# Two attention layers on 8 cores: the first pairs' w rows placed by engines, early q and k copies, second-layer weights loaded later, two inversions per pair, and another order at a layer's end

## The chip, the cores and the metric

One Trainium2 chip, all 8 cores, one image on each core, no exchange between them. The metric is the device time in microseconds of the slowest core; the time shown is the median of three runs. A profile records one more execution, on every core; its page and most of its rows here are of the slowest core, core 7.

## The reference, cut to what matters

```python
# x: (8, 32, 32, 192), one image per core; 12 heads of 16 channels
def layer(x, qkv_w, qkv_b, proj_w, proj_b, rel_pos_h, rel_pos_w):
    q, k, v = heads_of(_gn(x) @ qkv_w + qkv_b)       # second layer: qkv_w.T plus lora_A.T @ lora_B.T / 4
    attn = einsum('bqc,bkc->bqk', q * 16 ** -0.5, k)
    rel_h = einsum('bhwc,hkc->bhwk', r_q, Rh)        # Rh[i, j] = rel_pos_h[i - j + 31]
    rel_w = einsum('bhwc,wkc->bhwk', r_q, Rw)
    attn = softmax(attn + rel_h[..., :, None] + rel_w[..., None, :])
    return x + (attn @ v) @ proj_w + proj_b
x = layer(x, L0...)
x = layer(x, L1...)
```

`_gn` is a group norm over 32 groups without scale. The scores of one head are 1024 x 1024.

## The kernel before, in words

The five engines each run a program written out by hand; semaphores alone order them against each other. A layer goes through these stages.

**Norm and q, k.** VectorE takes moments, TensorE averages them (L491, L497), and q and k are made as float32r products of split operands (L513). ScalarE writes the high part (L697) and VectorE the low part (L815) of q into `q_both` and of k into `late`.

**Relative positions.** 16 units of TensorE work (L548), first eight for h, then eight for w, four lines each. A line is one product with a table of 128 columns, and a float32 product is two records in the trace. Each unit fills one PSUM bank; ScalarE copies it to the high part (L702), VectorE subtracts for the low part (L821). The h parts lie in `probs_ring`, the w parts in `split`.

**Values.** Four units (L559) make v; VectorE adds the bias (L832, `v_taken`).

**Attention.** Heads go in six pairs of two, 0 to 5; pair p has its operands in `q[p % 2]` and `k[p % 2]`, 128 rows in which stand q's high and low parts, the w rows (32 to 95), q again and the h rows (from 112). A pair has 8 steps (48 in a layer, n in the code). Score unit m (two for a step, one for each head, L566) fills one of three score buffers, ScalarE takes the exponential (L727) into a ring of three (`P_RING`), and the value products of a step (L576) are 4 products of 32 columns, written to the four column blocks of `acc`. `AHEAD` sets how many score units follow each step's values: 3, 2, 3, 0, after 4 at the start. Score unit 16p is the first of pair p and waits for all of its operands (L631). From key tile 2 on a unit takes a copy of q that VectorE makes (`spread`, L839, 3 copies a pair). At a pair's end VectorE divides by the sums (`normalise`, L841): transpose, 4 reciprocals, transpose, 4 products.

**Where the operands come from.** SP (SyncE) issues all loads in order. For pairs 0 and 1, q, k, h rows (L416) and w rows (`place_columns`, L390; one of four on ScalarE's queue) are copied from SBUF. GpSimd stores everything for pairs 2 to 5 in DRAM: three h stores (`scratch_h`, L466), then, after pair 0's operands have landed (L469), two w stores (L471), q (L474) and k (L475), 1 MB each. Pair p + 1's rows 16 onward are loaded (`place_stored`, L419) once the scores of pair p - 1 are all made (`s_done`, L445): h, w, q, k rows, each after its store. The first exponentials wait for h stores (L719), since they overwrite the h parts. GpSimd then loads the second layer's weights (L980); TensorE's low-rank products (L338, `hooks`) stand ahead of steps 4, 5, 6 of pair 1, and VectorE prepares the weights (L350 to L379) in pair 1, ahead of `spread(2)`.

**A layer's end.** The projection of pairs 0 to 3 and x are added up in PSUM ahead of time (`add_x`, `first_pairs`); `last_pairs` waits for the last pair's normalised heads. `last_unit` names the four banks.

In the names, `acc`, `scores`, `q` stand for tiles without their buffer numbers; `ld` or PEld is a weight load of TensorE.

Of the kernel before, what the change touches and what calls it, by code (L numbers as in the profile page):

```python
# [7 lines left out]
F32 = mybir.dt.float32  # L8
# [9 lines left out]
SIDE = 32  # L18
# [34 lines left out]
P_RING = 3  # L53
# [5 lines left out]
V_UNITS = KTILES // 2  # L59
LINE = QUADS * SIDE  # L60
# [34 lines left out]
def operand_loads(p):  # L95

    return sum(9 if m < 2 else 8 for m in range(p % 2, p + 1, 2))
# [15 lines left out]
def last_unit(t, m):  # L113

    return t.banks[m - 1][0:CH] if m else t.acc[PAIRS % 2][0:CH]


def head_block(n, e):

    return slice(VW * (2 * n + e), VW * (2 * n + e + 1))  # L120
# [27 lines left out]
class LayerSemaphores:  # L148


    def __init__(self, nc, tag, exact):
# [25 lines left out]
        self.rel_lo = sem("rel_lo")  # L177
        self.v_done = sem("v_done")
# [57 lines left out]
class Tiles:  # L236


    def __init__(self, nc, ctx):
# [5 lines left out]
        self.x_whole = sb("x_whole", [CH, NC2, N])  # L245
# [13 lines left out]
        self.table_w = sb("table_w", [128, SPAN, HEADS4])  # L259
# [12 lines left out]
        self.probs_ring = sb("probs_ring", [128, P_RING, 2, N])  # L272
# [20 lines left out]
        self.probs = [self.probs_ring[:, P_RING - 1 - i] for i in range(P_RING)]  # L293
# [10 lines left out]
        self.max_row = self.probs[2][0:1]  # L304
# [65 lines left out]
def set_tables(nc, dve, t, W, G):  # L370
# [3 lines left out]
    for e in range(EACH):  # L374
# [4 lines left out]
    last = nc.vector.tensor_tensor(t.table_w[:], t.table_rows[:, 1, :].unsqueeze(2).broadcast_to((128, SPAN, HEADS4)),  # L379
                                   t.own_head[:].unsqueeze(1).broadcast_to((128, SPAN, HEADS4)), ALU.mult)  # L380
# [5 lines left out]
def place_columns(eng, t, S, p, parts):  # L386

    for part in parts:
        at = COLUMNS + SIDE * part
        eng.dma_start(t.q[p][at:at + SIDE, :, 0, :].bitcast(F32), t.w_parts[part][p % 2:128:HALVES, 0, :].bitcast(F32)  # L390
                      ).then_inc(S.operands[p], 16)


def sync_layer(nc, sp, t, S, G, scratch, exact):
# [24 lines left out]
    def place_stored(p, i):  # L419
        place_rows(p, i)  # L420
        sp.wait_ge(S.w_stored, 32)
        sp.dma_start(t.q[i][COLUMNS:AGAIN, :, 0, :].bitcast(F32), scratch["w"][:, :, p % 2, p // 2 - 1]).then_inc(S.operands[i], 16)
# [16 lines left out]
    place_columns(sp, t, S, 0, (0,))  # L439
    place_columns(sp, t, S, 1, (0, 1))  # L440
# [13 lines left out]
def pool_layer(nc, pool, t, S, scratch):  # L454
# [23 lines left out]
def tensor_layer(nc, pe, t, S, W, proj_w, G, exact, clock, hooks):  # L478
# [147 lines left out]
    def ahead(first, count):  # L626
        for m in range(first, min(first + count, 2 * STEPS)):
            p, u = divmod(m, 2 * KTILES)
            s, e = divmod(u, 2)
            if s == 0 and e == 0:  # L630
                pe.wait_ge(S.operands[p % 2], 16 * operand_loads(p))  # L631
# [562 lines left out]
```

## Time and profile before

| | us |
|---|---|
| median of 3 runs | 330.23 (327.23 to 330.58) |
| the profiled execution | 329.37 |
| its span on core 7, the slowest | 327.6 |
| spans of the 8 cores | 317.7 to 327.6 |
| TensorE busy | 296.9 (91%) |
| ScalarE, VectorE busy | 230.8 (70%), 175.4 (54%) |

The span runs from the first to the last instruction of one core; 1.8 us of the execution's time lie around it. TensorE busy counts modelled ends of overlapping products, so that a stretch at 100% may still hold products that start one after another with pauses inside. Which stage has slack is seen from the chain of waits, not from these shares.

### The profile page before, as it was taken

The page shows a single profiled execution, that of the slowest core. Times are in us where ns is not written, and L with a number is a line of the kernel's source. Part 1 is how long each engine was busy: PE and PEld are TensorE (multiplying, and loading weights), DVE is VectorE, ACT ScalarE, POOL GpSimd, SP SyncE. Part 2 cuts the span into 40 slices and gives each one's busy share as a digit, 9 for nine tenths or more (in the row PEclk, how much of TensorE's full clock was granted, in tenths as well). Part 3 has the DMA queues.
Part 4 walks back from the last instruction along what each step waited for, and adds up shares of the span by engine and source line. Part 5 has one row for each costly group of instructions (what it writes and reads, how often), then busy time and mean ns, then how long its engine had stood idle before and what let it go on. Part 6 is the DMA issues. An engine that isn't in the chain of part 4 may idle for free.

```text
span 327.6 us, 4349 instructions; the slowest of 8 cores (317.7 to 327.6 us)
## 1 busy us (share of the span) xinstructions
PE 296.9 (91%) x1665; PEld 159.2 (49%) x1665; DVE 175.4 (54%) x333; ACT 230.8 (70%) x273; POOL 35.4 (11%) x45
## 2 busy tenths in 40 slices
PE   2599967997999998999999999399999999999992
PEld 1489964442444442444338899234434444444320
DVE  2699644064177644745178976404637373837070
ACT  1178525898369998999617954289989999999911
POOL 5307206200000000000000550310000000000000
PEclk9999997999599999999999999789999999999997
DMA  7409897998167395800000699895949394920003
GB/s 170 82 6 147 192 356 221 269 229 194 39 103 122 67 140 101 130 17 1 0 3 0 102 126 374 233 318 215 147 72 160 64 167 55 166 57 2 0 0 104
DMA packets 12635, 40.52 MB, mean 124 GB/s; under 512 B 2664, under 2 KB 3544, under 8 KB 11584
## 3 DMA queue, kind: packets, MB, share of 16 engines
q1 hardware_dynamic: 9216, 24.14, 41.3%
q0 software_dynamic: 3120, 15.44, 14.3%
q10 hardware_dynamic: 272, 0.60, 0.7%
q8 instruction: 14, 0.23, 0.3%
q14 instruction: 13, 0.11, 0.1%
HBM read 18.41 MB, written 15.47 MB: 103 GB/s over the span
## 4 chain that ended last, share of the span: by engine, by line
PE 64%; DMA 23%; DVE 5%; SPq 3%; POOL 2%; issue 1%; ACT 1%; POOLq 0%
PE scores L566 23%; PE acc L576 20%; DMA k<-scratch_k 7%; DMA lora_b<-in_L_lora_b 7%; PE scores L548 7%; PE scores L513 6%; DMA q<-split 6%; DMA v_bias<-in_L_v_bias 3%; PE scores L484 2%; PE acc L548 2%; PE scores L583 2%; DVE late L864 1%; PE acc L583 1%; PE acc L338 1%; SPq L408 1%
## 5 line engine op out<-in xcount | busy, mean ns | idle before, releaser
L727 ACT ACTIVATE probs_ring<-scores 128x1024 f32<-128x1024 f32 x192 | 180.6, 1034 | 42.4 <-PE scores L566 42.2
L566 PE MATMUL scores<-q,k 128*128 128x512 f32 x384 | 113.6, 428 | 12.2 <-DMA q<-split 10.3
L566 PEld LDWEIGHTS scores<-q,k 128*128 128x128 f32 x384 | 68.4, 195 | 86.4 <-ACT probs_ring L727 38.4
L576 PE MATMUL acc<-probs_ring,v 128*32 128x512 f32 x768 | 99.0, 610 | 0.0
L839 DVE CAST q<-q 112x2048 fp32r<-112x2048 f32 x36 | 42.0, 1223 | 65.2 <-DMA k<-scratch_k 38.5
L576 PEld LDWEIGHTS acc<-probs_ring,v 128*32 128x32 f32 x768 | 17.5, 109 | 41.2 <-issue 27.6
L864 DVE TENSOR_TENSOR late<-acc,inverses 32x512 f32<-32x512 f32 (+1 forms) x48 | 33.0, 687 | 1.5
L845 DVE STREAM_TRANSPOSE turned<-acc 128x512 f32<-128x512 f32 x12 | 8.6, 716 | 36.8 <-PE acc L576 36.8
L462 POOL CAST q<-q_both 128x512 fp32r<-128x512 f32 x12 | 12.2, 1063 | 139.4 <-DVE q_both L815 139.4
L513 PE MATMUL scores<-split 96*128 96x512 f32 x72 | 18.9, 423 | 0.0
L513 PEld LDWEIGHTS scores<-split 96*128 96x128 f32 x72 | 14.6, 205 | 3.6 <-DVE split L804 0.4
L484 PE MATMUL scores<-averages 96*96 96x192 f32 x48 | 12.2, 411 | 4.2 <-DMA averages<-in_averages 4.2
L852 DVE RECIPROCAL recips<-turned 32x16 f32<-32x16 f32 x48 | 11.8, 245 | 1.5
L484 PEld LDWEIGHTS scores<-averages 96*96 96x96 f32 x48 | 9.3, 207 | 5.5 <-DMA averages<-in_averages 4.2
L737 ACT ACTIVATE x<-acc 96x512 f32<-96x512 f32 x2 | 1.2, 594 | 14.6 <-DVE stats L1078 7.8
L548 PE MATMUL scores<-q,table_w 128*128 128x96 f32 x96 | 11.0, 275 | 0.0
L548 PE MATMUL scores<-q_both,table_h 128*128 128x96 f32 x96 | 11.0, 275 | 0.0
L548 PEld LDWEIGHTS scores<-q,table_w 128*128 128x128 f32 x96 | 10.9, 192 | 0.0
L548 PEld LDWEIGHTS scores<-q_both,table_h 128*128 128x128 f32 x96 | 10.9, 192 | 0.0
L583 PE MATMUL scores<-late,proj_w 128*96 128x512 f32 (+1 forms) x24 | 10.4, 616 | 0.0
L697 ACT ACTIVATE q_both<-scores,qk_bias 64x512 fp32r<-64x512 f32 x12 | 8.2, 685 | 2.6 <-PE scores L513 2.4
L685 ACT ACTIVATE std<-acc,eps 96x2 f32<-96x2 f32 x2 | 0.5, 260 | 13.5 <-PE acc L497 13.5
(91 smaller groups left out, 213.0 us busy)
## 6 DMA issues: line engine op xcount, KB each, us to landing
scratch_h<-probs_ring POOLq DMA_DIRECT2D x6, 1024.0 KB, 10.3
q<-scratch_h SPq DMA_DIRECT2D x20, 256.0 KB
scratch_w<-split POOLq DMA_DIRECT2D x4, 1024.0 KB, 9.6
q<-scratch_w SPq DMA_DIRECT2D x8, 512.0 KB
k<-scratch_k SPq DMA_DIRECT2D x24, 128.0 KB
scratch_q<-q_both POOLq DMA_DIRECT2D x2, 1024.0 KB, 15.6
scratch_k<-late POOLq DMA_DIRECT2D x2, 1024.0 KB, 16.9
q<-scratch_q SPq DMA_DIRECT2D x8, 256.0 KB
```

The lines of the kernel that those rows point to most:

```text
L462: nc.gpsimd.tensor_copy(turned, lines).then_inc(S.q_turned, 1)
L484: nc.tensor.matmul(t.banks[NC2 * NHALF - 1][0:CH, 0:2 * CH], t.averages[:, 0, :], t.averages[:].rearrange("p a c -> p (a c)"), start=True, ...
L513: last = nc.tensor.matmul(t.banks[u], (t.w_hi, t.w_lo)[w_part][:, c, bass.ts(tile, 128)], (t.x_hi, t.x_lo)[x_part][:, c, half(n)], start=( ...
L548: last = nc.tensor.matmul(dst, table, window(is_w, line), start=(i == 0), stop=(i == REL_LINES - 1), skip_group_check=True)
L566: last = nc.tensor.matmul(dst[:, half(n)], t.k[p % 2][:, e, bass.ts(s, 128)], t.q[p % 2][:, e, s // COLBLOCKS, half(n)], start=True, stop= ...
L576: last = nc.tensor.matmul(t.acc[p % 2][head_block(n, e), :], t.v[:, 2 * p + e, s, :], probs[:, e, half(n)], start=(s == 0), stop=(s == KTI ...
L583: return nc.tensor.matmul(dst, proj_w[rows, c, CH * oc:CH * (oc + 1)], t.heads[rows, c, queries], start=start, stop=stop)
L727: nc.scalar.activation(t.probs[n % P_RING][:, e, :], score_buffer(t, m)[:], ACT.Exp, bias=-SHIFT).then_inc(S.exp_done, 1)
L839: nc.vector.tensor_copy(t.q[p % 2][0:MAIN, :, v, :], t.q[p % 2][0:MAIN, :, 0, :].bitcast(F32)).then_inc(S.spread, 1)
L845: nc.vector.transpose(t.turned[:], acc[:]).then_inc(S.sums_turned, 1)
L852: nc.vector.reciprocal(t.recips[block, :], sums).then_inc(S.inverted, 1)
L864: nc.vector.tensor_tensor(t.heads[first:first + rows, chunk, half(n)], acc[block, :], t.inverses[block, :], ALU.mult).then_inc(S.behind_se ...
```

## The change

It does seven things.

1. The w rows of pairs 0 and 1 no longer go by DMA. Each line's product in the w units becomes four products of 32 columns, one per head, so that the w parts stand in blocks of 32 partitions per head. ScalarE copies pair 0's high rows and VectorE its low rows into `q[0]`, half after unit 12, half after unit 16 (2 and 2 on each engine); VectorE copies pair 1's (4) after the copies of q for pair 0. A semaphore `w_placed` counts them.
2. GpSimd's w stores start at the last low part, without waiting for pair 0's operands; their DRAM side is now walked in the order of the new partitions.
3. The value units are written to banks 6, 7, 6, 7; the last two stand between the first score units. VectorE makes the first copy of q for pair 0 between the second and third value unit.
4. The ring of exponentials has four places; one of them shares its memory with `x_whole`.
5. GpSimd loads the second layer's weights after pair 2's operands have landed. The low-rank products stand ahead of steps 3, 4, 5 of pair 3, and VectorE adds them in pair 3, then makes pair 4's copies, then prepares the weights.
6. `normalise` has 2 reciprocals over 64 partitions in place of 4 over 32.
7. At a layer's end `add_x(1)` moves ahead of the last step's values, `first_pairs(3)` ahead of `last_pairs(0)`; the check's transpose stands between `last_pairs(1)` and `last_pairs(2)` of the second layer.

```diff
-P_RING = 3
+P_RING = 4
+V_BANKS = (6, 7, 6, 7)
+HALF_W = (3 * REL_UNITS // 4, REL_UNITS)
+ADAPTED = 3
...
-    return sum(9 if m < 2 else 8 for m in range(p % 2, p + 1, 2))
+    return sum(7 if m < 2 else 8 for m in range(p % 2, p + 1, 2))
...
-    return t.banks[m - 1][0:CH] if m else t.acc[PAIRS % 2][0:CH]
+    return (t.acc[PAIRS % 2], t.banks[2], t.banks[3], t.banks[0])[m][0:CH]
...
-        self.probs = [self.probs_ring[:, P_RING - 1 - i] for i in range(P_RING)]
+        self.probs = [self.probs_ring[:, 2], self.probs_ring[:, 1], self.x_or_probs[:], self.probs_ring[:, 0]]
+        self.x_whole = self.x_or_probs[0:CH]
...
-    place_columns(sp, t, S, 0, (0,))
-    place_columns(sp, t, S, 1, (0, 1))
     place_rows(1, 1)
...
     pool.wait_ge(S.rel_lo, REL_UNITS)
-    pool.wait_ge(S.operands[0], 16 * operand_loads(0))
     for part in range(2):
-        pool.dma_start(scratch["w"][SIDE * part:SIDE * (part + 1)].rearrange("o e g u n -> (o e g) u n"), t.w_parts[part][:, 1:QUADS].bitcast(F32)
-                       ).then_inc(S.w_stored, 16)
+        pool.dma_start(scratch["w"][SIDE * part:SIDE * (part + 1)].rearrange("o g e u n -> (g e) o (u n)"),
+                       t.w_parts[part][:, 1:QUADS].bitcast(F32).rearrange("p u n -> p (u n)")).then_inc(S.w_stored, 16)
...
             if is_w:
-                table = t.table_w[:, SIDE - 1 - line:2 * SIDE - 1 - line].rearrange("p o h -> p (o h)")
-                dst = bank[:, bass.ts(i, LINE)].rearrange("p (u n) -> p u n", u=QUADS)
+                for h in range(HEADS4):
+                    table = t.table_w[:, h, SIDE - 1 - line:2 * SIDE - 1 - line]
+                    dst = bank[bass.ts(h, SIDE), bass.ts(i, LINE)].rearrange("p (u n) -> p u n", u=QUADS)
+                    last = nc.tensor.matmul(dst, table, window(is_w, line),
+                                            start=(i == 0), stop=(i == REL_LINES - 1), skip_group_check=True)
...
+    for u in range(V_UNITS // 2):
+        value_products(u)
+    pe.wait_ge(S.rel_lo, REL_UNITS)
+    pe.wait_ge(S.w_placed, 2 * EACH * COLBLOCKS)
...
-    begun = ahead(0, LEAD)
+    begun = ahead(0, 2)
+    value_products(2)
+    begun = ahead(begun, 1)
+    value_products(3)
+    begun = ahead(begun, LEAD - begun)
+    pe.wait_ge(G.late_loaded, LATE_LOADS)
...
+        if n == 0:
+            pe.wait_ge(S.v_taken, V_UNITS)
...
+        if n == STEPS - 1:
+            pe.wait_ge(S.exp_done, 2 * (STEPS - 1))
+            add_x(1)
...
-    act.wait_ge(S.rel_lo, REL_UNITS)
-    place_columns(act, t, S, 0, (1,))
+        if u + 1 in HALF_W:
+            act.wait_ge(S.rel_hi, u + 1)
+            for e in range(EACH):
+                dst, src = half_columns(t, HALF_W.index(u + 1), e, 0)
+                nc.scalar.activation(dst, src, ACT.Copy).then_inc(S.w_placed, 1)
...
-                act.wait_ge(S.h_stored[QUADS - 1 - n], 16)
+                act.wait_ge(S.h_stored[(2, 1, None, 0)[n]], 16)
...
+        if u == 1:
+            spread(0, (1,))
...
+        for e in range(2):
+
+            block = slice(head_block(0, e).start, head_block(NHALF - 1, e).stop)
...
-        pool.wait_ge(S[0].spread, VARIANTS - 1)
+        pool.wait_ge(S[0].v_taken, V_UNITS)
+        pool.wait_ge(S[0].operands[0], 16 * operand_loads(2))
         load_weights(pool, t, io[1], W[1])
...
-        hooks = {(1, 4): lambda: adapters(0), (1, 5): lambda: adapters(1), (1, 6): lambda: adapters(2), (2, 0): adapters_taken}
+        hooks = {(ADAPTED, 3): lambda: adapters(0), (ADAPTED, 4): lambda: adapters(1), (ADAPTED, 5): lambda: adapters(2),
+                 (ADAPTED + 1, 0): adapters_taken}
```

Three places show how the instructions move. First TensorE, from the last h units to the first values of a layer, before the change (table_w marks the w units, w,x_whole the value units, q,k the scores):

```order
L548 MATMUL scores<-q_both,table_h 128x6x16 x24
L548 MATMUL acc<-q,table_w 128x96 x8
L548 MATMUL scores<-q,table_w 128x96 x24
L559 MATMUL acc<-w,x_whole 128x192 x8
L559 MATMUL scores<-w,x_whole 128x192 x8
L566 MATMUL scores<-q,k 128x512 x8
L576 MATMUL acc<-probs_ring,v 32x512 x4
```

The same place after the change:

```order
L558 MATMUL scores<-q_both,table_h 128x6x16 x24
L553 MATMUL acc<-q,table_w 32x96 x32
L553 MATMUL scores<-q,table_w 32x96 x96
L571 MATMUL acc<-w,x_or_probs 128x192 x8
L577 MATMUL scores<-q,k 128x512 x4
L571 MATMUL acc<-w,x_or_probs 128x192 x4
L577 MATMUL scores<-q,k 128x512 x2
L571 MATMUL acc<-w,x_or_probs 128x192 x4
L577 MATMUL scores<-q,k 128x512 x2
L587 MATMUL acc<-probs_ring,v 32x512 x4
```

32 w products of 128 columns became 128 of 32, and half of the value units stand behind scores. Second GpSimd, the first layer's stores and the weights behind them, before:

```order
L466 DMA scratch_h<-probs_ring 128x2x1024 x3
L471 DMA scratch_w<-split 128x2048 x2
L474 DMA scratch_q<-q_both 128x2048
L475 DMA scratch_k<-late 128x2048
L319 DMA w<-in_L_qkv_w 96x2x576
```

And after:

```order
L474 DMA scratch_h<-probs_ring 128x2x1024 x3
L478 DMA scratch_w<-split 4x32x2048 x2
L481 DMA scratch_q<-q_both 128x2048
L482 DMA scratch_k<-late 128x2048
L324 DMA w<-in_L_qkv_w 96x2x576
```

The order is the same; the w stores have an outer length of 4 where it was 128, and other waits ahead of them and of the weights. Third TensorE at the end of a layer, before (x,ident is `add_x`, late,proj_w the projection):

```order
L643 MATMUL acc<-x,ident 96x512
L583 MATMUL acc<-late,proj_w 96x512
L576 MATMUL acc<-probs_ring,v 32x512 x8
L643 MATMUL scores<-x,ident 96x512
L583 MATMUL scores<-late,proj_w 96x512
L643 MATMUL scores<-x,ident 96x512
L583 MATMUL scores<-late,proj_w 96x512
L643 MATMUL scores<-x,ident 96x512
L583 MATMUL acc<-late,proj_w 96x512
L583 MATMUL scores<-late,proj_w 96x512 x4
```

And after:

```order
L594 MATMUL acc<-late,proj_w 96x512
L587 MATMUL acc<-x_or_probs,v 32x512 x4
L659 MATMUL scores<-x,ident 96x512
L587 MATMUL acc<-probs_ring,v 32x512 x4
L594 MATMUL scores<-late,proj_w 96x512
L659 MATMUL scores<-x,ident 96x512
L594 MATMUL scores<-late,proj_w 96x512
L659 MATMUL scores<-x,ident 96x512
L594 MATMUL scores<-late,proj_w 96x512
L594 MATMUL acc<-late,proj_w 96x512
L594 MATMUL scores<-late,proj_w 96x512 x3
```

One x product moved between the last two steps' values, and four products instead of five stand behind the last wait.

## Rows read from the trace of the kernel before

**Rows 1.** Chain that ended last, core 7: start us, us, what.

```profile
42.31 9.13 DMA q<-split
...
58.05 23.65 DMA lora_b<-in_L_lora_b
...
91.34 0.83 PE acc L338 x4
...
109.12 0.23 SPq L416
...
126.16 0.73 PE scores L566 x2
...
137.62 1.85 PE acc L576 x16
...
145.77 1.85 PE acc L576 x16
...
200.76 9.03 DMA q<-split
...
227.16 0.20 SPq L416
...
243.11 0.72 PE scores L566 x2
```

**Rows 2.** Timeline of core 7, first layer, around the first scores.

```profile
41.00 2.79 PE L559 MATMUL acc<-w,x_whole 96*128 96x192 f32 x16
...
45.13 0.75 DVE L832 TENSOR_TENSOR v<-scores,v_bias 128x96 f32<-128x96 f32 x4 [0.55 <-PE scores L559]
...
52.38 16.40 SPq L416 DMA_DIRECT2D q<-scratch_h  x4
...
54.94 0.16 PEld L576 LDWEIGHTS acc<-probs_ring,v 128*32 128x32 f32 x8 [0.36 <-ACT probs_ring L727]
...
65.67 3.50 DVE L839 CAST q<-q 112x2048 fp32r<-112x2048 f32 x3 [10.62 <-DMA q<-scratch_h]
```

**Rows 3.** DMA queues in 35 to 42.3 us: packets, MB, share of 16 engines.

```profile
q0 software_dynamic: 318, 1.26, 55.8%
```

**Rows 4.** The same in 42.3 to 44 us.

```profile
q1 hardware_dynamic: 29, 0.11, 16.5%
```

**Rows 5.** The same in 44 to 46 us.

```profile
q0 software_dynamic: 215, 0.84, 103.0%
q1 hardware_dynamic: 4, 0.00, 0.6%
```

**Rows 6.** Groups by form, core 7, 20 to 95 us: xcount | busy us, mean ns.

```profile
L548 PE MATMUL scores<-q,table_w 128*128 128x96 f32 x48 | 5.5, 275 | 0.0
```

**Rows 7.** A stretch: us, PE, PEld, DVE, ACT, POOL busy, clock, DMA share, GB/s.

```profile
111.30:112.30 1.00, 1.00 (x10) 0.29 (x12) 0.00 (x0) 1.00 (x2) 0.00 (x0) 1.00 0.48 152
```

**Rows 8.** DMA issues, 20 to 130 us: xcount, KB each, us to landing.

```profile
scratch_k<-late POOLq DMA_DIRECT2D x1, 1024.0 KB, 19.7
...
w<-in_L_qkv_w POOLq DMA_DIRECT2D x1, 432.0 KB, 15.0
```

**Rows 9.** Timeline of core 7, last values before the low-rank products and first after.

```profile
78.82 1.07 PE L576 MATMUL acc<-probs_ring,v 128*32 128x512 f32 x8
...
94.67 1.92 PE L576 MATMUL acc<-probs_ring,v 128*32 128x512 f32 x16
...
97.16 1.66 PE L566 MATMUL scores<-q,k 128*128 128x512 f32 x6 [0.56 <-DVE q L839]
```

**Rows 10.** Timeline of core 7, second layer's first values.

```profile
213.61 1.69 PE L576 MATMUL acc<-probs_ring,v 128*32 128x512 f32 x8
```

**Rows 11.** Timeline of core 7 at the second layer's end.

```profile
313.18 1.07 DVE L852 RECIPROCAL recips<-turned 32x16 f32<-32x16 f32 x4
...
317.21 1.10 PE L583 MATMUL acc<-late,proj_w 64*96 64x512 f32 x2 [0.38 <-DVE late L864]
317.93 3.16 PE L583 MATMUL scores<-late,proj_w 64*96 64x512 f32 x8
```

More of the change, by code:

```diff
@@ L547, in tensor_layer, with value_products @@
                 dst = bank.rearrange("p (u g r c) -> p u g r c", u=QUADS, g=COLBLOCKS, r=REL_LINES)[:, :, :, i]
-            last = nc.tensor.matmul(dst, table, window(is_w, line),
-                                    start=(i == 0), stop=(i == REL_LINES - 1), skip_group_check=True)
+                last = nc.tensor.matmul(dst, table, window(is_w, line),
+                                        start=(i == 0), stop=(i == REL_LINES - 1), skip_group_check=True)
         last.then_inc(S.rel_done, 1)
-    for u in range(V_UNITS):
-        unit = QK_UNITS + REL_UNITS + u
-        pe.wait_ge(S.rel_lo, REL_UNITS + u - 7)
+    def value_products(u):
+        if u < V_UNITS // 2:
+            pe.wait_ge(S.rel_lo, REL_UNITS - len(t.banks) + u + 1)
+        else:
+            pe.wait_ge(S.v_taken, u - V_UNITS // 2 + 1)
         pe.wait_ge(S.x_whole, NC2)
@@ L668, in tensor_layer @@
         begun = ahead(begun, AHEAD[n % len(AHEAD)])
-    add_x(1)
     first_pairs(1)
@@ L674, in tensor_layer @@
     add_x(3)
+    first_pairs(3)
     last_pairs(0)
     last_pairs(1)
-    first_pairs(3)
+    if turn_flags is not None:
+        turn_flags()
     last_pairs(2)
@@ L821, in vector_layer, with spread @@
         nc.vector.tensor_tensor(low, src, high.bitcast(F32), ALU.subtract).then_inc(S.rel_lo, 1)
+        if u + 1 in HALF_W:
+            dve.wait_ge(S.rel_lo, u + 1)
+            for e in range(EACH):
+                dst, src = half_columns(t, HALF_W.index(u + 1), e, 1)
+                nc.vector.tensor_copy(dst, src).then_inc(S.w_placed, 1)
+    def spread(p, variants):
+        dve.wait_ge(S.operands[p % 2], 16 * operand_loads(p))
+        if p < 2:
+            dve.wait_ge(S.w_placed, 2 * EACH * COLBLOCKS + 2 * EACH * p)
+        for v in variants:
+            nc.vector.tensor_copy(t.q[p % 2][0:MAIN, :, v, :], t.q[p % 2][0:MAIN, :, 0, :].bitcast(F32)).then_inc(S.spread, 1)
     dve.wait_ge(G.ones_set, 2)
     for u in range(V_UNITS):
-        bank = t.banks[(QK_UNITS + REL_UNITS + u) % len(t.banks)]
+        bank = t.banks[V_BANKS[u]]
         dve.wait_ge(S.v_done, u + 1)
@@ L833, in vector_layer @@
         last.then_inc(S.v_taken, 1)
-    def spread(p):
-        dve.wait_ge(S.operands[p % 2], 16 * operand_loads(p))
-        for v in range(1, VARIANTS):
-            nc.vector.tensor_copy(t.q[p % 2][0:MAIN, :, v, :], t.q[p % 2][0:MAIN, :, 0, :].bitcast(F32)).then_inc(S.spread, 1)
+        if u == 1:
+            spread(0, (1,))
     def normalise(p):
@@ L878, in vector_layer @@
     dve.wait_ge(G.late_loaded, LATE_LOADS)
-    spread(0)
+    spread(0, range(2, VARIANTS))
+    for part in range(2):
+        for e in range(EACH):
+            dst, src = columns_of(t, 1, e, part)
+            nc.vector.tensor_copy(dst, src).then_inc(S.w_placed, 1)
     if "spread" in hooks:
@@ L894, in vector_layer @@
             nc.vector.tensor_copy(t.max_t[:], t.acc[p % 2][0:2 * KTILES, 0:128]).then_inc(S.max_copied, 1)
-        elif p == 1:
-            if "weights" in hooks:
-                dve.wait_ge(S.w_stored, 32)
-                hooks["weights"]()
+        elif p == ADAPTED and "adapters" in hooks:
+            hooks["adapters"]()
         elif p == FULL_PAIRS:
@@ L902, in vector_layer @@
         if p + 1 < PAIRS:
-            spread(p + 1)
+            spread(p + 1, range(1, VARIANTS))
+        if p == ADAPTED and "weights" in hooks:
+            dve.wait_ge(S.w_stored, 32)
+            hooks["weights"]()
         normalise(p)
```

71 lines of the change are left out of this document (38 added, 33 removed).

## Prediction

> **What bounds the kernel now.** I read the spans of the cores first, then the chain of waits, then the timeline and the DMA queues where the chain leaves TensorE. In the attention stage the chain is TensorE: four steps take 145.77 - 137.62 = 8.15 us with no idle time, so 48 steps take 97.8 us and a pair of 8 steps 16.3 us [rows 1]. ScalarE's eight exponentials fit in the same 8.15 us. Neither the ring of four nor the two inversions make those steps shorter. The chain leaves TensorE at three kinds of places [rows 1]: the copy of the w rows, 9.13 us and 9.03 us, once in each layer; the second layer's weights, whose last piece was issued at 58.05 and landed 23.65 us later; and a pair's operands, issued at 109.12 and used at 126.16, 17.0 us later (16.0 us from 227.16 in the second layer). The last is the important one for what a gain is worth: a pair's load is issued when the pair before last has made its scores, and is needed 16.3 us after. It has no slack. So time won at the front stays won only as far as loads and stores move forward with it.
>
> **The front of the first layer.** The last low part is written at 42.3, and scores could not start before the DMA of 9.13 us ended; the first values stand at 54.94 [rows 2]. After the change two bounds replace it. (a) The copies: two each on ScalarE and VectorE after the last unit. Each has 512 elements a partition; the nearest row is three copies of 2048 in 3.50 us [rows 2], so one takes between 0.3 us, by length, and 1.2 us, and I take 0.45 by length and a start: about 43.2, at the worst 44.7. (b) The h rows of pair 0, a DMA as before, issued ahead. Queue q1 still moves 29 packets in 42.3 to 44 and 4 in 44 to 46 [rows 4, 5], and the w rows' copies are not ahead of these: the h rows land near 44.8. TensorE itself does two value units until 41.00 + 2.79 = 43.8 [rows 2]. The h rows end last: scores start at 44.8. Behind it stand, to the first values: two score units (0.55 each, an eighth of 8.15 less four steps' values of 0.93), a value unit (half of 2.79), a score unit, a value unit: 1.1 + 1.4 + 0.5 + 1.4 = 4.4 us, then VectorE's bias for the last unit, 0.75 us [rows 2], and so 5.2 us. The first values come at 50.0 in place of 54.94: **-4.9 us**. If the copies or the h rows were 1.5 us later, so would this be; if the DMA is early, the value units still bound it at 43.8, so -6 at best. P_RING takes the wait for the oldest h store away from step 2 and puts `v_done` there, long past.
>
> **The w units.** 128 products of 32 columns in place of 32 of 128. Before, 48 records of 96 columns take 5.5 us, 0.115 us each, and the stage of 64 records 7.3 us [rows 6]. After there are 256 records. The value products bound this: eight weight loads of 32 columns together take 0.16 us [rows 2], and a step's eight records of 512 columns share 0.93 us (16 in 1.85, [rows 1]). Four column blocks run at once there. If they do here, eight records cost no more than two did, and the stage takes 5.5 to 7.3 us; if nothing overlaps, 256 x 0.115 = 29 us. I take 7.3: **0**; a gain here would end in the wait for the h rows.
>
> **Stores and the pairs after.** GpSimd's w stores start at 42.3 and not at 52. Of 3 MB the h stores have moved 1.26 then [rows 3], and queue q0 moves 0.84 MB in 2 us [rows 5], so the rest ends near 47, and pair 1's h rows are issued there, not at 52.38 [rows 2]. Before they took until 65.67, when VectorE's copies begin [rows 2], 13.3 us; the same gives 60.3, and TensorE needs them at 62. No wait. Scores of pair 0 are all made 12.5 us after the first values (five steps and one unit on; 227.16 - 213.61 = 13.6 in the second layer [rows 1, 10], with its slow start in it), 62.5; with the load of 17.0 us pair 2 is there at 79.5 and needed at 78.8: +0.7.
>
> One thing speaks against even that. The w store's DRAM side has now an outer length of 4, not 128. The h rows' loads have an outer length of 8, and while only they are in flight the 16 DMA engines are 48% busy [rows 7]: they use half of the engines. If the store takes four in the same way, 1 MB at 0.84 MB / 2 us / 16 = 0.026 MB/us for each engine [rows 5] takes 9.8 us in place of 2.4, two at a time on eight engines, and q and k (4.9 us) and h rows (4.7 us) stand behind or beside them: 47 + 9.8 + 4.9 + 4.7 = 66.4 at the least, and SP wants k at 66.5. With some contention k's rows come 1.3 us late: +1.3. The Trainium skill (DMA: Bandwidth & Descriptors, "Why a DMA increments its semaphore by 16 and not by 1") says that a DMA runs on the largest number of engines up to 16 that divides the outermost length of both sides, which makes eight of the h rows, as the trace agrees, and four of this store. Together **+2.0 us** in the first layer; bounds: 0 (the loads move forward fully) and +6.4 (below).
>
> **The weights.** Before, steps from 78.82 to 94.67 took 15.85 us [rows 9]. Four steps are 8.15 and three low-rank products 0.83 each [rows 1], so 5.2 us were lost to the wait and the slow clock after it: **-5.2 us**. VectorE's preparation ahead of pair 2's copies cost 0.56 [rows 9], and stands behind pair 4's copies now: **-0.6**. The products themselves remain (2.5 us), now in pair 3. But the weights' DMAs (432 KB for the largest [rows 8], with the small ones some 0.6 MB) now start together with pair 3's load. At q0's speed they are 1.5 us of all engines, with the small pieces that they consist of perhaps 4; I take 2.6. Pair 3's load becomes 17.0 + 2.6 against 16.3: +3.3, of which I take **+3.0** since VectorE's copies for pair 2 no longer wait. Pair 4 waited before (126.16, 17.0 us against 16.3, and some 1.2 us idle); now the low-rank products fill that: **-1.2**.
>
> **The ends.** Four inversions take 1.07 us, two of the same length half, -0.54 [rows 11]. `add_x(1)` ahead of the last values puts 0.86 us on the path to the transpose, and one product less stands behind the last wait, where five took 317.21 to 321.1 [rows 11]: +0.86 - 0.86. **-0.5 us** in the first layer; in the second the check's transpose now stands before two of the products: **-0.3**.
>
> **The second layer.** Low part at 200.74, the DMA of w rows 200.76 [rows 1]; h rows from the same stage 2.5 us later, 203.2, first values 208.4 in place of 213.61 [rows 10]: **-5.2**. The record there took 1.69 us in place of 1.07 at the lower clock; TensorE no longer idles 5 us ahead of it: **-0.6**. Pair 2 comes late as above, less 0.3 that it waited before: **+1.7**. No weights.
>
> **Sum.** -4.9 + 2.0 - 5.2 - 0.6 + 3.0 - 1.2 - 0.5 - 5.2 - 0.6 + 1.7 - 0.3 = -11.8. The profiled execution took 329.37 (span 327.6 and 1.8 around it), 0.3% under the median of 330.23; it becomes 317.6, and I forecast 317.5 for the median. The low-rank stall was this core's; the others gain 6 to 9 us from shorter spans, 317.7 to 324.5, so core 7 stays among the slowest.
>
> **Rivals.**
> 1. *The loads follow the front.* DMAs of 17 us shrink where the w rows' 1 MB in each layer is gone. The terms +2.0, +3.0 and +1.7 go: 311. For it: the load took 16.0 in the second layer. Against: in the first layer queues are full until 82.
> 2. *The stores give most of it back.* Before, k's store landed 19.7 us after its issue at 55.2 [rows 8], 22.9 us after the first of the four. From 47 and with 5 us more for the uneven w stores k is in DRAM at 75, its rows at 85, and pair 2 is 6.4 us late in place of 2.0; the same in the second layer: 317.5 + 2 x 4.4 = 326. The sign is a long wait of SyncE for `w_stored` to `k_stored`, and scores waiting for k.
> 3. *Slower: both w stores on the same four engines.* 2 MB on four engines of 0.026 MB/us are 19.5 us, then q, k and h rows 9.6, with a quarter more for contention: 47 + 36 = 83, pair 2 at 93, 14.4 us late in place of 2, in both layers: 317.5 + 25 = 342. It decides from pair 2 being 8 us late in each layer; below that the front's gain outweighs it. Against it: nothing in the program puts the second store on the engines of the first. The Trainium skill, in the section named above, says that the engines follow a cursor, which makes them different ones; no row shows it.
> 4. *The w units don't overlap.* 29 us in place of 7.3, twice, on the forecast: 360. Speaking against it are the eight loads in 0.16 us.
>
> **How the numbers follow.** Forecast 0.61 (its own range 312 to 322), rival 1 0.12, rival 2 0.17, rival 3 0.07, rival 4 0.03. About 1% of this kernel, 3.3 us, can be told from no change. Faster by more than that is the forecast, rival 1 and most of rival 2: 0.83; within 1%: part of rival 2, 0.06; slower: rivals 3 and 4, 0.11. The range from 309 to 329 leaves out rivals 3 and 4 and the ends of the others.
>
> **What would show it.** In the changed profile: no DMA of w rows in the chain; first scores 2.5 us after the last low part, h rows as what they wait for, and first values 5 us on; w units in 7 us or less, four weight loads of 32 columns close together; the w stores landing 10 us or more after the h stores; scores of pair 2 in both layers waiting for k by 1 to 3 us; pair 3 by 3 us in the first layer alone; low-rank products without a wait and the clock at full from 80 to 90. The forecast is wrong if pair 2 is 8 us late, if the w stage exceeds 9 us, or if the first scores come more than 4 us after the last low part.

## The result and the profile after

The changed kernel takes 340.52 us (median of 6 runs, 339.44 to 370.94) and the kernel before 329.84 in the same comparison: 1.0355 times as long, 95% interval 1.0312 to 1.0398. The forecast of 317.5 us, faster by 4%, was wrong in sign and 23 us too low. The run of 370.94 us had one die at a lower granted clock (0.81 to 0.83) and is not in the ratio. In the rows below the score products are L577, the value products L587, the reads of h rows L426 and the stores L474 to L482 of the changed file.

Nothing is odd about one core. All eight are longer, 331.5 to 341.9 us in place of 317.7 to 327.6 (four rows of the view of the cores, changed kernel):

```profile
core 4: 339.3 us, clock 0.947
core 5: 333.8 us, clock 0.957
core 6: 341.9 us, clock 0.947
core 7: 331.5 us, clock 0.962
```

The chain that ended last, core 6 (start us, us, what), leaves TensorE at the h rows of pair 1 in both layers. In place of the DMAs of w rows of some 9 us [rows 1] stand two of 23 to 24 us:

```profile
50.11 22.84 DMA q<-scratch_h
...
99.23 12.28 DMA k<-scratch_k
...
215.16 23.88 DMA q<-scratch_h
```

The timeline of the same core around the first scores and around pair 1's first scores (start, us, engine, line, names; idle time ahead and its releaser in brackets). The first two rows of TensorE are the front of the layer as forecast: scores at 43.59 behind the h rows, first values at 48.75 in place of 54.94 [rows 2]. GpSimd issues the w stores at 40.13, SyncE pair 1's h rows at 49.39, and TensorE then stands for 11.78 us:

```profile
40.13 1.56 POOL L478 DMA_DIRECT2D scratch_w<-split  x2 [3.97 <-DVE split L853]
...
43.59 1.16 PE L577 MATMUL scores<-q,k 128*128 128x512 f32 x4 [2.08 <-DMA q<-probs_ring]
...
48.75 1.07 PE L587 MATMUL acc<-probs_ring,v 128*32 128x512 f32 x8 [0.41 <-issue]
49.39 6.75 SPq L426 DMA_DIRECT2D q<-scratch_h  x2
...
72.99 1.22 PE L577 MATMUL scores<-q,k 128*128 128x512 f32 x2 [11.78 <-DMA q<-scratch_h]
```

What the DMA engines do meanwhile is in the stretches (columns as in [rows 7], the last but one is the DMA share). Before, core 7:

```profile
50.00:60.00 10.00, 8.42 (x38) 4.60 (x42) 3.52 (x3) 7.00 (x8) 7.22 (x10) 0.83 0.81 223
60.00:73.00 13.00, 13.00 (x80) 5.22 (x73) 4.62 (x6) 11.73 (x13) 0.00 (x0) 1.00 0.96 251
```

After, core 6. Half of the engines' time is empty while TensorE waits for DMAs, and TensorE, idle, is granted 0.62 of its clock on average, a mix of its two levels, and 0.73 in the stretch after:

```profile
50.00:60.00 10.00, 10.00 (x62) 4.44 (x61) 3.67 (x5) 8.77 (x10) 0.00 (x0) 1.00 0.53 127
60.00:73.00 13.00, 1.22 (x11) 0.31 (x3) 0.03 (x1) 2.49 (x3) 0.00 (x0) 0.62 0.48 182
73.00:80.00 7.00, 7.00 (x33) 2.64 (x34) 4.37 (x5) 3.88 (x4) 0.00 (x0) 0.73 0.33 112
```

The DMA queues of core 6 in 51 to 57 us (packets, MB, share of 16 engines): the stores' queue q0 holds 48.1% of the engines' time, 7.7 of 16, and q1, with the h rows issued at 49.39, gets five packets through in 6 us:

```profile
q0 software_dynamic: 72, 0.56, 48.1%
q1 hardware_dynamic: 5, 0.02, 0.8%
```

The same in 57 to 72 us. The h rows move now, and the two queues together again hold 48.1%. That fits loads that share the stores' half of the engines, with the other half empty.

```profile
q0 software_dynamic: 301, 1.84, 35.4%
q1 hardware_dynamic: 210, 0.78, 12.7%
```

SyncE sees both w stores in DRAM, and goes on to pair 2's w rows, only at 77.51, 37 us after the first of them was issued (the q and k stores, issued at 41.68 and 42.26, are in flight beside them):

```profile
77.51 0.62 SPq L432 DMA_DIRECT2D q<-scratch_w  x1
```

For the experiments one table is worked out over all eight cores of each kernel's profiled execution, as a single core's chain need not be typical (the cores of one kernel lie 1 to 6 us apart in p0). It has the start of ScalarE's first exponential in the first layer (E0), the time from there to the first exponential of pair 1 (p0), from that to pair 2's (p1) and so on, the time from the first layer's last exponential to the second layer's first (turn), the second layer's p0 to p2, and from its last exponential to the end. Each is the median of the cores, in us. A pair without a wait takes 16.3; for p0 of the new order 19.2 is an estimate, as the exponentials begin ahead of two value units of 1.46 us. Where E0 is late, in e8 and e11, p0 can be shorter than that.

```
                         E0    p0    p1    p2    p3   turn   p0    p1    p2   end
before                  51.7  17.1  17.8  17.9  16.3  51.8  16.2  16.3  16.7  18.5
after                   44.8  28.4  18.9  16.5  19.3  45.5  27.7  18.7  16.4  17.4
e2 padded, outer 4      45.3  28.5  19.0  16.8  19.3  44.5  29.4  18.6  16.3  17.3
e1 store in eight       44.9  24.4  18.4  16.5  19.3  44.8  21.3  18.4  16.3  17.4
e3 outer 128            45.0  22.4  17.9  17.5  19.3  44.7  19.6  16.9  16.3  17.3
e4 stores held          45.5  22.1  18.2  17.0  19.3  44.8  20.9  18.5  16.4  17.3
e7 weights early        44.7  26.0  20.5  16.6  16.9  44.5  20.3  16.9  16.3  17.4
e5 h of unit 0 second   44.7  21.1  18.2  16.9  19.3  44.8  19.4  16.8  16.8  17.3
e6 h rows outer 16      48.4  20.1  16.3  16.3  19.0  47.9  19.5  16.3  16.3  17.4
e8 h stores later       48.9  17.5  16.6  16.3  19.1  48.4  18.4  16.3  16.3  17.3
e11 behind pair 0       50.3  18.4  18.4  16.6  18.7  50.3  17.9  16.9  16.6  17.2
```

The first two lines have the result in them. Against before, E0 is 6.9 us earlier and the turn 6.3 shorter, and p0 is 11.3 and 11.5 us longer, of which by that estimate some 3 us are the value units that moved behind E0, and 9.2 and 8.5 the wait.

### The profile page after: what moved, and what is told of

Read it like the earlier page. It is cut to its first block, busy times and chain, and to the rows that moved or that the text cites. A ratio compares the mean times of both kernels' runs of the same rounds, so it can differ in the third digit from the quotient of the medians.

```text
span 341.9 us, 5117 instructions; the slowest of 8 cores (331.5 to 341.9 us)
## 1 busy us (share of the span) xinstructions
PE 295.7 (86%) x2049; PEld 156.2 (46%) x2049; DVE 178.0 (52%) x325; ACT 236.1 (69%) x281; POOL 34.7 (10%) x45
## 3 DMA queue, kind: packets, MB, share of 16 engines
q0 software_dynamic: 4656, 15.44, 15.1%
## 4 chain that ended last, share of the span: by engine, by line
PE 60%; DMA 31%; SPq 4%; POOL 1%; issue 1%; DVE 1%; ACT 1%; ACTq 0%
PE scores L577 22%; PE acc L587 20%; DMA q<-scratch_h 14%; DMA scratch_h<-probs_ring 8%; DMA k<-scratch_k 7%; PE scores L520 5%; PE scores L558 3%; PE scores L594 3%; PE scores L491 2%; DMA v_bias<-in_L_v_bias 2%; PE scores L659 2%; PE acc L594 1%; SPq L411 1%; PE acc L558 1%; SPq L418 1%; SPq L426 1%
## 5 line engine op out<-in xcount | busy, mean ns | idle before, releaser
L759 ACT ACTIVATE probs_ring<-scores 128x1024 f32<-128x1024 f32 x144 | 137.4, 1033 | 41.1 <-PE scores L577 40.5
L577 PE MATMUL scores<-q,k 128*128 128x512 f32 x384 | 115.7, 431 | 30.5 <-DMA q<-scratch_h 21.8
L577 PEld LDWEIGHTS scores<-q,k 128*128 128x128 f32 x384 | 68.5, 196 | 105.0 <-issue 24.3
L587 PE MATMUL acc<-probs_ring,v 128*32 128x512 f32 x576 | 72.5, 602 | 0.8 <-issue 0.8
L759 ACT ACTIVATE x_or_probs<-scores 128x1024 f32<-128x1024 f32 x48 | 46.5, 1022 | 20.0 <-PE scores L577 20.0
L886 DVE STREAM_TRANSPOSE turned<-acc 128x512 f32<-128x512 f32 x12 | 8.6, 716 | 48.1 <-PE acc L587 48.1
L587 PEld LDWEIGHTS acc<-probs_ring,v 128*32 128x32 f32 x576 | 13.6, 109 | 32.9 <-issue 28.3
L587 PE MATMUL acc<-x_or_probs,v 128*32 128x512 f32 x192 | 28.2, 662 | 0.0
L470 POOL CAST q<-q_both 128x512 fp32r<-128x512 f32 x12 | 12.3, 1068 | 110.9 <-DVE q_both L847 110.9
L571 PE MATMUL acc<-w,x_or_probs 96*128 96x192 f32 x64 | 12.3, 344 | 0.0
L571 PEld LDWEIGHTS acc<-w,x_or_probs 96*128 96x128 f32 x64 | 11.5, 203 | 0.8
## 6 DMA issues: line engine op xcount, KB each, us to landing
scratch_h<-probs_ring POOLq DMA_DIRECT2D x6, 1024.0 KB, 11.5
```

The costliest lines, as they stand in the source:

```text
L470: nc.gpsimd.tensor_copy(turned, lines).then_inc(S.q_turned, 1)
L571: last = nc.tensor.matmul(t.banks[V_BANKS[u]][:, C * s:C * (s + 1)], t.x_whole[:, c, bass.ts(2 * u + s, 128)], t.w[:, c, 2 * C:3 * C], sta ...
L577: last = nc.tensor.matmul(dst[:, half(n)], t.k[p % 2][:, e, bass.ts(s, 128)], t.q[p % 2][:, e, s // COLBLOCKS, half(n)], start=True, stop= ...
L587: last = nc.tensor.matmul(t.acc[p % 2][head_block(n, e), :], t.v[:, 2 * p + e, s, :], probs[:, e, half(n)], start=(s == 0), stop=(s == KTI ...
L759: nc.scalar.activation(t.probs[n % P_RING][:, e, :], score_buffer(t, m)[:], ACT.Exp, bias=-SHIFT).then_inc(S.exp_done, 1)
L886: nc.vector.transpose(t.turned[:], acc[:]).then_inc(S.sums_turned, 1)
```

## Experiments

The theory from the profile of the changed kernel: the w store's outer length of 4 puts each of the two stores on four DMA engines, and what is queued behind them waits. The rivals: the store writes rows 32 KB apart in DRAM; or it starts ten microseconds earlier and so meets pair 1's h rows.

### The store cut, padded and laid out anew (e1, e2, e3)

e1 leaves every address as it is and only cuts the store:

```diff
-        pool.dma_start(scratch["w"][SIDE * part:SIDE * (part + 1)].rearrange("o g e u n -> (g e) o (u n)"),
-                       t.w_parts[part][:, 1:QUADS].bitcast(F32).rearrange("p u n -> p (u n)")).then_inc(S.w_stored, 16)
+        for h in range(HEADS4):
+            g, e = divmod(h, EACH)
+            pool.dma_start(scratch["w"][SIDE * part:SIDE * (part + 1), g, e], t.w_parts[part][bass.ts(h, SIDE), 1:QUADS].bitcast(F32)
+                           ).then_inc(S.w_stored, 16)
```

> The changed kernel with each of the two w stores cut into four, one for each head block (32 rows of 8192 bytes, outer length 32 on both sides); the addresses in DRAM, 32 KB apart from row to row, are the same. Theory A (the outer length of 4 puts each store on four DMA engines, and the h, q and k traffic queues behind them): the 4-byte packets of queue q0 fall from 4656 to about 3100, pair 1's h rows land by 60 to 63 in place of 73, pair 2 starts its scores by 81 in place of 91, and the time is 316 to 323. Rival B (rows 32 KB apart in DRAM are slow to write): nothing moves, 335 to 343. Rival C (the stores start ten microseconds earlier and meet pair 1's h rows): h rows still land after 68, 332 or more.

e3 lays the scratch out as the store writes it; e2 is the same with one unused row of 8192 bytes behind each head block, and differs from e3 in nothing else (`SIDE + 1` for `SIDE` in the first line below). With the unused row the store's DRAM side is 4 pieces of 32 rows, without it one of 128. A pair's w rows are read by two DMAs in both:

```diff
-               "w": dram("w", [2 * SIDE, HALVES, EACH, QUADS - 1, N])}
+               "w": dram("w", [2, HALVES, EACH, SIDE, QUADS - 1, N])}
...
-        pool.dma_start(scratch["w"][SIDE * part:SIDE * (part + 1)].rearrange("o g e u n -> (g e) o (u n)"),
+        pool.dma_start(scratch["w"][part, :, :, 0:SIDE].rearrange("g e o u n -> (g e) o (u n)"),
```

> The changed kernel with the w scratch laid out as the store writes it (part, head block, row), 256 KB of a head block in one piece, and one unused row of 8192 bytes behind each head block, so that the store's outer length stays 4; the w rows of a pair are read by two DMAs. Theory A (four engines): as slow as the changed kernel, 335 to 345, h rows of pair 1 after 70, and about 1500 more 4-byte packets than in the kernel before. Rival B (the stride of 32 KB): fast, 316 to 325.

> As the last one without the unused row: the store's DRAM side is one piece and its outer length 128. Theory A: 316 to 323, h rows of pair 1 by 62, pair 2's scores by 81; the difference from the padded kernel is all of what the changed kernel lost, 15 us or more. Rival B: the same time as the padded kernel. Rival C (earlier start of the stores): 332 or more.

Measured: e1 327.56 us (0.9946 of the kernel before, 0.9907 to 0.9985); e2 341.61 (1.0368, 1.0301 to 1.0435); e3 325.51 (0.9872, 0.9784 to 0.9961). One unused row costs 16.1 us, with the same bytes in the same descriptors of 8192 bytes. The stride falls as a cause (e1 has it and is 13 us faster than after; e2 hasn't it and is as slow), and so does the early start, which all of them share. The pages' rows for q0 say how the work was dealt out (packets, MB, share). The changed kernel:

```profile
q0 software_dynamic: 4656, 15.44, 15.1%
```

e3, and the kernel before has the same count:

```profile
q0 software_dynamic: 3120, 15.44, 14.8%
```

Four stores make 1536 packets more, 384 each, for the same bytes, and these are packets of 4 bytes (the trace has 1872 such packets in q0 for the changed kernel and e2, 336 for e3 and before; the pages have 4200 packets under 512 B for e2 and 2664 for e3). 384 is 12 times 32: a store that runs on 4 engines puts 32 rows on each, and the count fits 32 small packets on each of the 12 others. No view shows which engine a packet ran on. The Trainium skill (DMA: Bandwidth & Descriptors, "Why a DMA increments its semaphore by 16 and not by 1") has the number of engines as the largest up to 16 that divides the slowest dimension of both sides: 4 for after and e2, 16 for e1 and e3. The order of the four times agrees.

The theory's numbers were met in part. e3's share of q0 in 51 to 57 us, core 0, is full where after's was 48.1%:

```profile
q0 software_dynamic: 236, 1.69, 105.0%
```

But e1 and e3 were expected at 316 to 323 us, and are at 327.6 and 325.5; pair 1's h rows, expected by 62 or 63, reach VectorE's copies at 66.8 in e3 and 67.7 in e1 (medians). e1 and e3 lie 2 us apart and their intervals overlap; e1's eight issues keep GpSimd longer, so that its q store is issued at some 45 us in place of 42. At a mark of 2%, e2 is slower than the kernel before and e1 the same, and for e3 it is unclear. The 8 us between e3 and the forecast are a second miss, which the rest goes after.

### Early stores and the order of the h stores (e4, e5)

e4 puts `pool.wait_ge(S.operands[0], 16 * operand_loads(0))` back ahead of e3's w stores. e5 is e3 with the h store of unit 0, which pair 1 reads, as the second:

```diff
-    for u in range(QUADS - 1, -1, -1):
+    for u in (2, 0, 1):
...
-        self.probs = [self.probs_ring[:, 2], self.probs_ring[:, 1], self.x_or_probs[:], self.probs_ring[:, 0]]
+        self.probs = [self.probs_ring[:, 2], self.probs_ring[:, 0], self.x_or_probs[:], self.probs_ring[:, 1]]
```

> The kernel of e3 (w store with outer length 128, 325.5 us) with GpSimd's wait for pair 0's operands put back ahead of the w stores, so that they start behind the h rows of pair 0, some 3 us later. If early stores that share the engines with the h stores hold up pair 1's h rows (the 3.1 us by which pair 0 in e3 is longer than the 19.3 us that it takes without a wait), pair 0 falls to 20 to 21 and the time by 1 to 3 us, unless k's store moves back by as much. If the collision costs nothing, k's rows are 2 to 3 us later and the time is 326 to 330.

> The kernel of e3 with the h stores in the order 2, 0, 1 in place of 2, 1, 0, and the third and fourth buffer of exponentials placed to match. Pair 1's h rows then wait for two stores of the three. If their late landing is due to the last h store landing at 53 to 54, they come 4 to 5 us sooner and pair 0 takes 19.3 to 20 us in both layers: 321 to 323. If they are bound by the engines' total traffic (w, q and k stores in flight), they come at most 1 to 2 us sooner: 324 to 326.

Measured: e4 325.66 us (0.9927, 0.9867 to 0.9987), the same as e3, with the stores at 44.8 in place of 40.4 and p0 at 22.1 in place of 22.4. The collision of the w stores with pair 1's h rows costs nothing that can be seen. e5 321.93 us (0.9808, 0.9743 to 0.9873), the time that the first theory gave, in part by luck: the columns of the table add up to 1.6 of the 3.6 us against e3, and the two intervals overlap. Of its mechanism only a part shows: pair 1's h rows are issued at 47.2 us in place of 50.1 (median), yet take 17.9 us from issue to VectorE's copies in place of 16.2, and p0 falls by 1.3 us in the first layer and 0.2 in the second. More than half of the earlier start is given back; by what is not shown, traffic in the queues being the likely cause.

### How many engines read the h rows (e6)

A pair's h rows were two DMAs of outer length 8. e6 reads them by one of 16, on e5; for that the 16 rows stand in the order part, row in place of row, part, in the one-hot table too:

```diff
+            sp.dma_start(t.q[i][MAIN:128].rearrange("p e v n -> p (e v) n").bitcast(F32), scratch["h"][p // 2, :, :, p % 2]
+                         ).then_inc(S.operands[i], 16)
...
-        onehot[MAIN + 2 * r + part, np.arange(KROWS * SIDE)] = 1
+        onehot[MAIN + KROWS * part + r, np.arange(KROWS * SIDE)] = 1
```

> e5 with a pair's h rows read by one DMA of outer length 16 in place of two of 8 (the rows of the one-hot table in another order to match). If the outer length sets how many engines a DMA uses, the stretch with only h rows in flight, where the DMA share was 0.48, shows over 0.8, a pair's load takes 13 to 14.5 us in place of 16 to 17, pairs 1 and 2 lose their 1 to 2 us and the time is 1 to 4 us below e5's, 317 to 321. If the engines are chosen another way, the share stays near 0.5 and the time at e5's.

Measured: 323.79 us (0.9839, 0.9771 to 0.9906), above what was expected, out of two effects that work against each other. The loads did what was hoped: from the issue of a pair's h rows to VectorE's copies 14.0 to 14.4 us in place of 15.1 to 16.4 (medians, pairs 2 to 5 of the second layer), and p1 and p2 are 16.3 in both layers by the median; two cores still wait 1.6 and 2.1 us for k's rows and have 17.6 and 18.2 in p2. The stretches show it. e5, core 1, where the load of pair 5 was issued at 121.10; its tail, 14 to 17 us on, runs at half share with TensorE running out of work:

```profile
135.00:138.00 3.00, 2.40 (x14) 0.71 (x12) 0.00 (x0) 3.00 (x4) 0.00 (x0) 1.00 0.50 102
```

e6, core 1, load issued at 119.58:

```profile
125.40:128.00 2.60, 2.60 (x15) 1.02 (x13) 2.43 (x6) 2.60 (x4) 0.00 (x0) 1.00 0.97 176
128.00:131.00 3.00, 3.00 (x19) 1.34 (x22) 2.91 (x7) 3.00 (x5) 0.00 (x0) 1.00 1.07 219
131.00:134.00 3.00, 3.00 (x22) 1.31 (x14) 0.53 (x1) 2.34 (x3) 0.00 (x0) 1.00 0.49 75
134.00:137.00 3.00, 3.00 (x21) 0.99 (x20) 2.97 (x3) 3.00 (x4) 0.00 (x0) 1.00 0.00 0
```

The other effect is at the front. Pair 0's h rows are still two DMAs of outer length 8 with the same bytes, but each now writes 8 adjacent partitions in place of every second one, and E0 is 3.7 us later. Timelines of core 5, TensorE; e5, then e6:

```profile
43.36 2.04 PE L580 MATMUL scores<-q,k 128*128 128x512 f32 x4 [2.56 <-DMA q<-probs_ring]
```

```profile
46.45 2.04 PE L583 MATMUL scores<-q,k 128*128 128x512 f32 x4 [5.18 <-DMA q<-probs_ring]
```

The Trainium skill (SBUF — State Buffer, "Door 1: The DMA port swizzle") has four neighbouring partitions share one port of the DMA side; by that map each of the two DMAs reaches two ports at a time in place of four. The later landing agrees with it, and e11, below, shows it without the stores.

### When the h stores begin (e8, e11)

Both are e6 with the h stores held: in e8 to the tenth unit of the w stage's count (`REL_UNITS // 2 + 2`), in e11 until pair 0's operands are there.

> The kernel of e6 with the h stores begun at the tenth unit of the w stage's count in place of the eighth, 1.0 to 1.5 us later. In e6 pair 0's h rows, issued at 34, waited 5.5 us longer than TensorE's value units, where e5 waited 2.3, and the first exponential stood at 48.4 in place of 44.7. If they stand behind the h stores' packets on the same engines, they land 1.5 to 3 us sooner here, the first exponential comes at 45.5 to 47, and the time is 318 to 321. If they are slow because they go to adjacent partitions, the first exponential stays at 48 and the time at 322 to 325.

> The kernel of e6 with the h stores behind pair 0's operands altogether. The h rows of pair 0 then have the engines for themselves: by the half of the engines they land some 4 us after their issue, at 38 to 40, the first exponential comes at 44 to 45, and pair 0 takes 19.3 us plus what pair 1's h rows are now late (stores 3 to 4 us later): 0 to 3 us. 315 to 320. If only the placement matters, the first exponential is still at 47 or later.

Measured: e8 318.79 us (0.9686, 0.9579 to 0.9792), the fastest kernel of this study; e11 326.73 (0.998, 0.9949 to 1.0011), where 315 to 320 was expected. Pair 0's h rows did come sooner: the first scores, which wait for them, stand at 47.1 in e6, 45.4 in e8 and 44.7 in e11 (medians). But in e11 they have the engines for themselves and still stand 11.6 us behind the issue, where some 4 us and then the landing at 38 to 40 was expected. The loads' queue of e11, core 1, in 36 to 42 us, with nothing else in flight, and then e5's in the same stretch, to every second partition and beside 1.14 MB of stores:

```profile
q1 hardware_dynamic: 111, 0.42, 51.2%
```

```profile
q1 hardware_dynamic: 109, 0.41, 26.5%
```

The same bytes take half of the engines' whole time in e11 and a quarter in e5. So the adjacent partitions cost engine time of their own, nearly twice as much, and the h stores in flight add to it in e6.

In neither did the first exponential come sooner, since a wait that the expectations had left out takes over: the first exponential writes into the buffer that the first h store reads. Timeline of e11, core 1, ScalarE:

```profile
50.45 1.94 ACT L766 ACTIVATE probs_ring<-scores 128x1024 f32<-128x1024 f32 x2 [8.80 <-DMA scratch_h<-probs_ring]
```

e8's stands at 50.76 on core 1 and waits for the same store. In e6 the same operation stood at 48.24 on core 1 and waited for the scores. So e8 has the expected time without the expected cause, an earlier first exponential. e8 gains in p0, 17.5 in place of 20.1, which is more than the 0.5 us that its E0 is late; the medians of the cores make it 2.2 us over both layers, the times 5.0. Which of the front's transfers gave that is not settled, and e8's and e6's intervals touch. That e8 is faster than the kernel before, by 2 to 4%, is clear; it is the only one that is, at a mark of 2%.

### The weights and the layer's end (e7, e9, e10)

e7 is e3 with `ADAPTED = 1` and GpSimd's old wait (`S[0].spread`, 3) ahead of the weights' loads. e9 is e3 with four inversions and the accumulator's old blocks; e10 is e3 with the old order of the projection and the flags' transpose last.

> The kernel of e3 with the second layer's weights, low-rank products and their preparation back in pair 1, where the kernel before has them. The forecast gave the move -5.2 - 0.6 + 3.0 - 1.2 = -4.0 us: if that holds, this one takes 329 to 330. If on most cores the products in pair 1 were hidden behind the wait for k's rows and only one or two cores stalled, pair 1 is 0 to 2 us longer, pair 3 is 16.3 in place of 19.3 us, and the time is 323 to 326, more only if a core shows the stall of 5 us.

> The kernel of e3 with four inversions in place of two (and the accumulator's blocks in their old order). The forecast gave the two inversions 0.5 us at a layer's end: from the last exponential to the end 17.9 us in place of 17.4 as the median of the cores, and VectorE's row of inversions 1.07 us in place of 0.53. A rival: the projection's first products hide it and the stretch stays at 17.4.

> The kernel of e3 with the old order at a layer's end: x of unit 1 behind the last values, the first pairs' product of unit 3 behind the second last_pairs, the flags' transpose last. The forecast gave this order 0 in the first layer and 0.3 us in the second. The stretch from the last exponential to the end was 18.5 us before and 17.4 in the changed kernel, with 0.5 of the 1.1 us by the inversions: this kernel should show 17.7 to 18.0.

Measured: e7 326.34 us (0.9944, 0.988 to 1.0009) against e3's 325.51. By the medians the early place saves 2.4 us in p3 and costs 2.6 in p1, where the three products stand, and 3.6 in p0, where the weights' loads (issued from 51.80 on core 2) meet pair 1's h rows. From E0 to the layer's last exponential it is 112.5 us in e7 and 110.6 in e3 (medians), so moving them was a gain of some 2 us; the times differ by 0.8, too little to tell. The forecast had 4.0, and the 329 to 330 us that would follow from it are not what e7 takes. e9: last exponential to the end 17.8 in place of 17.3, as the row of the inversions grew by as much, core 1, e9 and then e3:

```profile
312.32 1.07 DVE L896 RECIPROCAL recips<-turned 32x16 f32<-32x16 f32 x4
```

```profile
305.60 0.53 DVE L895 RECIPROCAL recips<-turned 64x16 f32<-64x16 f32 x2
```

e10: 17.7. The old order has the transpose 1.2 us sooner (3.4 us after the last exponential in place of 4.6), and the flag 2.1 us later behind that. Single runs gave 326.83 and 325.44, too few for a difference of 0.5 us.

## Why the prediction was wrong

**The step that failed** is pair 1's h rows: "issued there, not at 52.38 ... the same gives 60.3, and TensorE needs them at 62. No wait." They landed at 72.95, and the wait, with the clock at 0.62 and 0.73 after it, is the result. Two numbers of the step were off. The h stores were to be in DRAM near 47; SyncE saw the last one at 49.3 (median; before 51.2). The w stores beside them are not what made it late, as e4, which holds these back by 4 us, has 49.7 where e3 has 50.1; the cause of these 2 us is open. And, with four times the weight, the time of the h rows had been carried over as 13.3 us; from issue to copies it is 22.8 us by the median of the cores (before 12.3, e3 16.2), as by the shares of q0 and q1 they run on the eight engines that the w stores hold: five packets in 51 to 57 us.

**The sign had been seen and mis-sized.** The prediction weighs the outer length of 4 and says four engines, two stores on eight; q0's 48.1% bears that out. But it added the price, +1.3 us, only to k's rows of pair 2, which stand far back, and none to the h rows that stand right behind the stores. e2 against e3 puts the outer length at 16.1 us. The rate was off too: 0.026 MB/us an engine from [rows 5], where 0.56 MB in 6 us on 7.7 engines are 0.012. Rival 3 (342 us, 0.07) had nearly the measured time, but by luck: it has a pair 14.4 us late in each layer, where the wait is 9.2 and 8.5 us, its mechanism, both stores on the same four engines, is not what the share shows, and its place was pair 2 and not pair 1. The w stores took 37 us from issue to SyncE's going on, on core 6, instead of 9.8; with that, eight engines are enough. Why an engine is only half as fast as assumed is open.

**The front** came as forecast: first values at 49.1 by the median of the cores, 54.0 before, 4.8 us sooner (forecast 4.9), the h rows as the last wait. The w units had been given 7.3 us with bounds of 5.5 and 29; the groups of core 6 in 31 to 39 us (busy us, mean ns) have 5.9 for 256 products, so four column blocks do overlap and rival 4 falls:

```profile
L553 PE MATMUL scores<-q,table_w 128*32 128x96 f32 x192 | 4.4, 246 | 0.4 <-issue 0.4
...
L553 PE MATMUL acc<-q,table_w 128*32 128x96 f32 x64 | 1.5, 248 | 0.0
```

**The low-rank stall**, -5.2, was a core's and not the kernel's: before, p1 was 22.9 us on core 7 and 20.8 on core 5, and 17.8 on the other six. **Pair 3's +3.0** was met in size by luck. It was to be a late load ahead of pair 3, which the table has in p2, and p2 is 16.5, no longer than before: the load took 16.8 us in place of 16.2, so the weights' DMAs cost 0.6 and not 2.6. Only core 6, the slowest, shows what was forecast, with pair 3's scores 4.02 us behind k's rows and p2 20.5. The 3 us of the other cores stand in p3 (19.3 in place of 16.3), 2.5 of them the three products of 0.83 us, which were expected to fill a wait (-1.2) that most cores did not have. **The ends** gave more than forecast: from the last exponential to the last copy of x 13.5 and 12.7 us in the first layer (-0.8, forecast -0.5), and -1.1 in the second (-0.3).

**The 8 us between e3 and the forecast** have no experiment that takes them apart. By these medians there stand behind them the h rows still 3.2 us late in p0, the loads of 16.2 us and more that keep p1 and p2 at 17.9 and 17.5, and the stall's 5.2 us that most cores never had to give. e5, e6 and e8 take most of the first two away. e8's 318.8 us lie near the forecast, but it holds four more changes, and says nothing for the forecast of this one.

## What to carry to other kernels

Look at the outer length of both sides of every DMA whose layout an edit touches: a store that drops from 128 to 4 keeps its bytes and its rows of 8192 bytes, and two such stores in each layer cost 16 us. Price it at the first transfer that is queued behind it, whoever issues that, not at the store's own reader. A stall in the chain of the slowest core is worth only what it stands above the next core, so read the same step on all of them before it goes into a sum. Where a buffer is both stored from and written next, the start of the store bounds the writer: e11 freed the engines for pair 0's rows, its first scores came 2.4 us sooner than e6's, and its first exponential 1.9 us later.

## What the runs showed of the hardware

- A store of 128 rows of 8192 bytes with outer length 4 comes with 384 packets of 4 bytes more than with outer length 128, 1536 for the four stores of this kernel, and with two of them in flight, beside the q and k stores, q0 held half of the 16 engines (48.1%, core 6, 51 to 57 us). The busy eight moved 0.012 MB/us each in that stretch, e3's sixteen 0.018 (1.69 MB in 6 us, core 0): the busy ones were no faster for the idle ones beside them.
- Two loads of outer length 8 behind them added nothing to that half: q0's 35.4% and q1's 12.7% in 57 to 72 us are again 48.1%.
- One read of 0.5 MB with outer length 16, in place of two of 0.25 MB with 8, shortens a pair's whole load from 16 to 14 us (e5, e6) and takes the waits out of p1 and p2 on most cores.
- The same bytes to 8 adjacent partitions in place of every second one landed some 3 us later with the h stores in flight (e6, e5), and took nearly twice the engine time even with nothing else in flight: 0.42 MB in 51.2% of 6 us (e11), 0.41 MB in 26.5% (e5).
